# A four-layer graph kernel: attention heads in row layout, in strips of the array, with one pool of banks

### What does this kernel compute?

```python
# x, adj: (32, 256, 256); h = relu(layernorm(x)) ahead of each layer
# layer 0
q, k = split(h @ W_qk.T);  v = h @ W_v.T
w = softmax(sum((q @ k.T) / 8 * adj, -1, keepdims=True), axis=1)
x = x + w * v
# layer 1: 8 heads of 32 columns
q, k, v = (h @ W.T + b for W, b in ((Wq, bq), (Wk, bk), (Wv, bv)))
scores = (q_head @ k_head.T) * 32 ** -0.5 * (adj + adj)
attn = softmax(scores, -1)
x = x + concat(attn @ v_head) @ Wo.T + bo
# layer 2
x = x + (adj @ (h @ W + b)) / adj.sum(-1, keepdims=True)
# layer 3
Xw = h @ Wv + bv;  sj, si = Xw @ aw[:d, 0], Xw @ aw[d:, 0]
alpha = adj * exp(leaky_relu(sj[:, None, :] + si[:, :, None] + ab, 0.2))
T = alpha / (alpha.sum(-1, keepdims=True) + 1e-12)
x = x + relu(h @ Wk[0] + T @ h @ Wk[1] + T @ T @ h @ Wk[2] + bk.sum(0))
```

### Which lines change?

- Scores: q and k stay in SBUF in float32 with the head's 32 columns on 32 partitions. Four heads' scores are made together by matmuls of depth 32 that lie in the four row strips of the array, each head into a bank of its own. The way through DRAM, its split into parts and the stacks are gone.
- After the mask, GpSimd only negates the row maxima (128x2). ScalarE takes exp in row layout, in place, with the row sum as a by-product. TensorE then turns the exp, and ScalarE or VectorE copies the turned block to SBUF.
- Context: the values (128 rows x 32 columns) are stationary, in the four column strips, and the turned exp moves with 256 columns. The result is already turned; the inverse sums are widened, turned and multiplied in. The value bias goes through the output weights once, by a small product at the start.
- All 8 banks are one pool. Each dense product is split into a first step (two of three passes, which need only the high part of one operand) and a second one.
- Layer 3 takes Prelu and one Exp in place of two Exps and a maximum.
- A new order of steps (DUE), with an owner for each step that can go to one of two engines; loads are in the table too; last steps and stores by halves of a graph.

The diff, cut to its core:

```diff
+STRIPS = 4
 LEAST = -3.0e38
 EPS = 1e-5
 
-SCORE_BANKS = 1
-WORK_BANKS = 6 - SCORE_BANKS
+BANKS = 8
 BANK = 512
 
-STACK_RING = 2
-HEAD_RING = 3
-
-
-HEAD_STEPS = ("scores", "masked", "centred", "scores_turn", "probs", "context")
+ROW_RING = 6
+COL_RING = 8
...
+OWNER = {
+    "adj_t": "SSSS", "norm0": "VGGG", "adj_hi": "SSSS", "adj_lo": "VGVG", "split_hi": "SSSVVSSSS",
+    "split_lo": "VGVGGGVGG", "qk0": "SSSS", "norm1": "GGVG", "k1": "SVSS", "q1": "SSVS", "x1_bias": "GGGG",
+    "v1": "SSVS", "pt": "VSVVSSVSSVSVSSSSVSSVSSVVSVSSSSSS", "s_wide": "GGVV", "r": "VSSS", "c_lo": "GGGV",
+    "x2_bias": "VVGV", "norm2": "VVVG", "norm3": "VVGG", "xw1": "VSVV", "alpha": "VGVV", "alpha_lo": "GVGV",
+    "xw0": "SVSS", "y1_lo": "GGVG", "xw0_bias": "VGGG",
+}
...
-            def stack(g, way, dst, parts):
-                for c, part in enumerate(parts):
-                    sp.dma_start(dst[c * HD:(c + 1) * HD, g % STACK_RING].bitcast(F32),
-                                 way[g, part].rearrange("(h e) n -> e h n", e=HD)).then_inc(s_stack[g % STACK_RING], 16)
...
-                if step == "q_leave":
-                    sp.wait_ge(s_q1, g + 1)
-                    sp.dma_start(q_way[g].rearrange("s (t p) n -> p s t n", p=P), left_hl[:, g, :, :, 0:N].bitcast(F32))\
-                        .then_inc(s_q_way[g], 16)
-                if step == "k_leave":
-                    sp.wait_ge(s_k1, g + 1)
-                    sp.dma_start(k_way[g].rearrange("s (t p) n -> p s t n", p=P), right_hl[:, g].bitcast(F32))\
-                        .then_inc(s_k_way[g], 16)
-                if step == "qk_stack":
-                    if g >= STACK_RING:
-
-                        sp.wait_ge(s_scores, H * (g + 1 - STACK_RING))
-                    sp.wait_ge(s_q_way[g], 16)
-                    stack(g, q_way, q_stack, Q_PARTS)
-                    sp.wait_ge(s_k_way[g], 16)
-                    stack(g, k_way, k_stack, K_PARTS)
+                if step == "load_x":
...
-                if step == "centred":
-
-                    pool.wait_ge(s_masked, g * H + h + 1)
-                    slot = (g * H + h) % HEAD_RING
-                    for r in range(NT):
-                        at = slice(r * N, (r + 1) * N)
-                        last = nc.gpsimd.tensor_scalar(masked[:, slot, at], masked[:, slot, at], -1.0,
-                                                       s_top[:, slot, r:r + 1], ALU.mult, ALU.add)
-                    last.then_inc(s_centred, 1)
...
+                if step == "neg":
+                    pool.wait_ge(*done("masked", g, h))
+                    nc.gpsimd.tensor_scalar(s_neg[:, g, h], s_top[:, g, h], -1.0, 0.0, ALU.mult, ALU.add)\
+                        .then_inc(signal(step, g, h), 1)
...
-                if step == "probs":
-                    act.wait_ge(s_scores_t, g * H + h + 1)
-                    if g * H + h >= HEAD_RING:
-                        act.wait_ge(s_context, g * H + h + 1 - HEAD_RING)
-                    nc.scalar.activation(probs[:, (g * H + h) % HEAD_RING], bank_t[:, :], ACT.Exp, scale=-1.0)\
-                        .then_inc(s_probs, 1)
...
+                    if step == name:
+                        act.wait_ge(s_bias_cols, 16 * 3)
+                        if g >= 2:
+                            act.wait_ge(*done("scores", g - 2, 1))
+                        act.wait_ge(*done(name + "_ml", g))
+                        for k in range(KT):
...
+                if step == "exp":
+                    act.wait_ge(*done("neg", g, h))
+                    for r in range(NT):
+                        at = slice(r * N, (r + 1) * N)
+                        last = nc.scalar.activation(row_slot(g, h)[:, at], row_slot(g, h)[:, at], ACT.Exp,
+                                                    bias=s_neg[:, g, h, r:r + 1], accum_out=s_sum[:, g, r, h:h + 1])
+                    last.then_inc(signal(step, g, h), 1)
+                if step == "pt":
+                    at = g * H + h
...
+                    nc.scalar.activation(col_slot(g, h), whole("heads_turn", g, h), ACT.Copy).then_inc(signal(step, g, h), 1)
...
-                if step == "edge_exp":
-
-                    act.wait_ge(s_e_ps, g + 1)
...
+                if step == "e_relu":
+                    act.wait_ge(*done("edge_mm", g))
                     for r in range(NT):
-                        nc.scalar.activation(spare[:, g, 0, r], whole("xw2_mm", g)[:, 0:N], ACT.Exp, bias=e_bias[:, g, r, 0:1])
-                        last = nc.scalar.activation(spare[:, g, 1, r], whole("xw2_mm", g)[:, 0:N], ACT.Exp,
-                                                    bias=e_bias[:, g, r, 1:2], scale=0.2)
-                    last.then_inc(s_e, 1)
+                        last = nc.scalar.activation(spare[:, g, 1, r], whole("edge_mm", g)[:, 0:N], ACT.Prelu,
+                                                    bias=e_bias[:, g, r, 0:1], alpha=0.2)
+                    last.then_inc(signal(step, g), 1)
+                if step == "e_exp":
+                    act.wait_ge(*done("e_relu", g))
+                    nc.scalar.activation(spare[:, g, 1], spare[:, g, 1], ACT.Exp).then_inc(signal(step, g), 1)
...
+                            row_slot(g, h)[:, r * N:(r + 1) * N], scores_ps(g, h)[:, r * N:(r + 1) * N], adj_n[:, g, r, :],
+                            SCALE1, LEAST, ALU.mult, ALU.max, s_top[:, g, h, r:r + 1])
+                    last.then_inc(signal(step, g, h), 1)
...
+                if step == "s_inv":
+                    for all_done in all_of("exp", g, range(H)):
+                        dve.wait_ge(*all_done)
+                    nc.vector.reciprocal(s_inv[:, g], s_sum[:, g]).then_inc(signal(step, g), 1)
+                if step == "s_wide":
+                    dve.wait_ge(*done("s_inv", g))
+                    nc.vector.tensor_copy(rows[:, g].rearrange("p t (h e) -> p (t h) e", e=HD),
+                                          s_inv[:, g].rearrange("p t h -> p (t h)").unsqueeze(2).broadcast_to([P, NT * H, HD]))\
+                        .then_inc(signal(step, g), 1)
...
+                if step == "c":
+                    dve.wait_ge(*done("r", g))
+                    dve.wait_ge(*done("context", g, 1))
+                    nc.vector.tensor_tensor(spare[:, g, 1], halves("context", g, N), rows[:, g], ALU.mult)\
+                        .then_inc(signal(step, g), 1)
...
-            def split_product(dst, lhs, rhs):
-                passes = [(k, p, q) for k in range(KT) for p, q in ((0, 0), (0, 1), (1, 0))]
-                for n, (k, p, q) in enumerate(passes):
-                    last = nc.tensor.matmul(dst, lhs(p, k), rhs(q, k), start=n == 0, stop=n == len(passes) - 1)
+
+
+            LEFT_FIRST = (((0, 0), (0, 1)), ((1, 0),))
+            RIGHT_FIRST = (((0, 0), (1, 0)), ((0, 1),))
+
+            def passes(dst, lhs, rhs, which, first, wide, outputs=(0, 1)):
+                for r in outputs:
+                    todo = [(p, q, k) for p, q in which for k in range(KT)]
+                    for n, (p, q, k) in enumerate(todo):
+                        begins = first and n == 0 and (wide or r == 0)
+                        ends = not first and n == len(todo) - 1 and (wide or r == outputs[-1])
+                        last = nc.tensor.matmul(dst[:, r], lhs(p, k, r), rhs(q, k, r), start=begins, stop=ends)
                 return last
...
                 if step == "scores":
-                    at = g * H + h
-                    if at == 0:
-
-                        pe.wait_ge(s_edge_w, 1)
-                    if h == 0:
-                        pe.wait_ge(s_stack[g % STACK_RING], stacked(g))
-                    if at >= SCORE_BANKS:
-
-                        pe.wait_ge(s_masked, at + 1 - SCORE_BANKS)
+                    pe.wait_ge(*done("q1", g))
+                    pe.wait_ge(*done("k1", g))
                     for r in range(NT):
-                        last = nc.tensor.matmul(bank_s[at % SCORE_BANKS][:, r * N:(r + 1) * N], q_stack[0:DEEP, g % STACK_RING, ORDER[h], r * P:(r + 1) * P],
-                                                k_stack[0:DEEP, g % STACK_RING, ORDER[h], :], start=True, stop=True)
-                    last.then_inc(s_scores, 1)
-                if step == "scores_turn":
-                    at = g * H + h
-                    pe.wait_ge(s_centred, at + 1)
-                    if at > 0:
-                        pe.wait_ge(s_probs, at)
-                    turn(bank_t, lambda r, k: masked[:, at % HEAD_RING, r * N + k * P:r * N + (k + 1) * P]).then_inc(s_scores_t, 1)
+                        for i in range(STRIPS):
+                            at = slice(i * HD, (i + 1) * HD)
+                            last = nc.tensor.matmul(scores_ps(g, h * STRIPS + i)[:, r * N:(r + 1) * N],
+                                                    q_cols[at, g % 2, h, r * P:(r + 1) * P], k_cols[at, g % 2, h, :],
+                                                    start=True, stop=True)
```

(167 more changed lines are left out.)

847 lines of the change are left out of this document (407 added, 440 removed), and 68 rows, old and new, of tables (BANKS, DUE, FIRST_BANK, FREED_BY).

### What does the profiler show before the change?

One profiled execution on the slowest core, in us unless ns is written; L12 is line 12 of the kernel. 1 busy time (PEld: TensorE's weight loads), 2 busy tenths in 40 slices (PEclk: granted clock), 3 DMA queues, 4 the chain that ended last, 5 costly groups with the idle time before them and its releaser, 6 DMA issues.

```text
span 214.6 us, 3404 instructions; the slowest of 8 cores (187.0 to 214.6 us)
## 1 busy us (share of the span) xinstructions
PE 180.5 (84%) x1168; PEld 174.4 (81%) x1168; DVE 124.8 (58%) x465; ACT 73.8 (34%) x143; POOL 89.5 (42%) x135
## 2 busy tenths in 40 slices
PE   0388095796949998999999999999999998799981
PEld 0267094595939987999999999999998997599980
DVE  2286319979945752351465224237588988763475
ACT  2262731335321741132212222122324236775520
POOL 1146652151503593331353332236431315185881
PEclk9999769589996988555575555557999999999997
DMA  4998960005796899700181000000000000000104
GB/s 129 261 246 153 241 96 0 0 3 195 153 262 180 253 184 289 157 0 0 46 210 40 3 2 0 0 0 0 3 0 0 3 2 0 3 0 3 49 2 147
DMA packets 18864, 17.78 MB, mean 83 GB/s; under 512 B 1696, under 2 KB 18720, under 8 KB 18848
## 3 DMA queue, kind: packets, MB, share of 16 engines
q1 hardware_dynamic: 18848, 17.57, 33.0%
HBM read 12.32 MB, written 5.24 MB: 82 GB/s over the span
## 4 chain that ended last, share of the span: by engine, by line
PE 53%; DVE 16%; DMA 13%; SPq 12%; issue 3%; ACT 1%; POOL 1%; DVEq 0%; POOLq 0%; ACTq 0%
PE work L778 20%; PE bank_c L865 15%; PE bank_t L772 9%; DMA k_stack<-k_way 8%; PE bank_s L846 6%; SPq L312 5%; DMA x_odd<-in_L_gnn_bk 4%; PE work L772 2%; SPq L335 2%; DVE stats L618 2%; DVE x_odd L585 2%; DMA q_way<-left_hl 2%; DVE spare L631 1%; DVE spare L585 1%; SPq L306 1%
## 5 line engine op out<-in xcount | busy, mean ns | idle before, releaser
L403 POOL TENSOR_SCALAR heads<-heads,s_top 128x256 f32<-128x256 f32 x64 | 30.2, 483 | 53.6 <-DVE s_top L691 53.5
L865 PEld LDWEIGHTS bank_c<-v_heads,heads 128*128 128x128 f32 x256 | 44.2, 261 | 0.0
L691 DVE CUSTOM_DVE_ANT_0 heads<-bank_s,adj_n 128x256 f32<-128x256 f32 x64 | 24.6, 422 | 32.5 <-PE bank_s L846 32.4
L865 PE MATMUL bank_c<-v_heads,heads 128*128 128x33 f32 x256 | 43.0, 326 | 0.0
L487 ACT ACTIVATE heads<-bank_t 128x512 f32<-128x512 f32 x32 | 19.1, 598 | 56.4 <-PE bank_t L772 56.3
L772 PE MATMUL bank_t<-ident,heads 128*128 128x128 f32 x128 | 28.3, 364 | 0.5 <-ACT heads L487 0.5
L778 PE MATMUL work<-w_v,xt_hl 128*128 128x384 f32 (+1 forms) x96 | 22.0, 399 | 5.8 <-DVE xt_hl L636 5.6
L778 PEld LDWEIGHTS work<-w_v,xt_hl 128*128 128x128 f32 x96 | 20.7, 263 | 6.4 <-DVE xt_hl L636 5.9
L846 PE MATMUL bank_s<-k_stack,q_stack 96*128 96x256 f32 x64 | 20.5, 414 | 4.1 <-DMA k_stack<-k_way 4.1
L772 PEld LDWEIGHTS bank_t<-ident,heads 128*128 128x128 f32 x128 | 21.7, 190 | 0.6 <-POOL heads L403 0.6
L778 PE MATMUL work<-left_hl,right_hl 128*128 128x256 f32 (+1 forms) x144 | 18.8, 285 | 1.2 <-DVE left_hl L721 0.7
(11 more groups left out here) (115 smaller groups left out, 282.9 us busy)
## 6 DMA issues: line engine op xcount, KB each, us to landing
q_stack<-q_way SPq DMA_DIRECT2D x12, 256.0 KB, 5.4
k_stack<-k_way SPq DMA_DIRECT2D x12, 256.0 KB, 7.4
k_way<-right_hl SPq DMA_DIRECT2D x4, 512.0 KB, 3.4
q_way<-left_hl SPq DMA_DIRECT2D x4, 512.0 KB, 8.7
x_even<-in_x SPq DMA_DIRECT2D x4, 256.0 KB, 6.9
adj_n<-in_adj SPq DMA_DIRECT2D x4, 256.0 KB, 6.7
out_x<-x_even SPq DMA_DIRECT2D x4, 256.0 KB, 2.2
spare<-in_L_gnn_Wk SPq DMA_DIRECT2D x2, 256.0 KB, 9.2
```

The lines of the kernel that those rows point to most:

```text
L403: last = nc.gpsimd.tensor_scalar(masked[:, slot, at], masked[:, slot, at], -1.0, s_top[:, slot, r:r + 1], ALU.mult, ALU.add)
L691: last = nc.vector.tensor_tensor_reduce(masked[:, slot, r * N:(r + 1) * N], bank_s[at % SCORE_BANKS][:, r * N:(r + 1) * N], adj_n[:, g, r, :],
L865: last = nc.tensor.matmul(ctx_ps[:, r, h % HG, :], probs[:, at % HEAD_RING, k * N + r * P:k * N + (r + 1) * P], v_heads[:, g, k, ORDER[h], ...
```

### What were the times without the change?

| | |
|---|---|
| time, median of 3 executions | 201.78 us (201.08 to 202.4) |
| profiled execution, span of the slowest core (core 1) | 214.6 us, mean granted clock 0.811 |
| the other cores | 187.0 us (core 6, clock 0.942) to 198.4 us (core 4, clock 0.893) |
| busy on core 1 | PE 180.5, PE weight load 174.4, DVE 124.8, POOL 89.5, ACT 73.8 us |
| chain that ended last, by engine | PE 53%, DVE 16%, DMA 13%, SP's queue 12% |
| chain, by line | products L778 20%, context L865 15%, turns of the heads L772 9%, DMA to k_stack 8%, scores L846 6% |
| DMA | 17.78 MB; 12.32 MB read from and 5.24 MB written to HBM |

### Did it help?

Faster: a run takes 25.0% less time than it did.

The kernel after takes 149.93 us (median of 4 executions, 149.35 to 150.49), the kernel before 202.09 us on the same chip. The ratio is 0.7497, with a 95% interval of 0.7415 to 0.7579: 52 us less.

The account below looks back on a forecast made before the run. The prediction took TensorE as the bound where the change acts and summed 201.8 - 22 (heads) - 6 (DRAM) + 5 (VectorE waits) - 3 (split passes, half stores) = 176, less about 3 for the slowest core: 173 us, between 162 and 185.

Parts of the forecast that it names:

- A head falls from 1.56 to 0.87 us, 22 us in all: TensorE's scores, context and turns: four strips at once cut a head to 0.87 us, saving 22 us over 32 heads.
- The estimate of 0.43 us for a float32 matmul of 256 columns: Scores and context on TensorE: each such matmul takes 0.43 us, and four heads need eight for scores and eight for context.
- The way through DRAM costs 6 us: Transfer of k before the scores, 7.79 us, goes; TensorE filled part with other work, so 6 us are saved.
- Slow cores bring 3 us more: Heads on half-clock cores gain twice as much, pulling the slowest core down by about 3 us more.
- TensorE will wait for VectorE, 5 us back: After the change VectorE's 125 us are close to TensorE's 133, so waits for VectorE give back 5 us.
- Split passes and half stores bring 3 us: Dense products keep their work of 1.44 us for twelve; split passes and half stores save perhaps 3 us.

### Why was the prediction wrong in size?

The forecast was 173 us, 29 us less than before, with a range down to 162; measured were 149.93 us, 52 less. The main cause of the gain is the one that was forecast: the eight matmuls of four heads run at once in four strips of the array, in 1.0 to 1.1 us. With the strips undone they take 3.46 us and the new kernel takes 186.18 us, 36 of the 52 us back. Against the old form of the heads, which was cheaper than one without strips, the heads save 19 us. The other 33 us are what the forecast undervalued: idle time of TensorE and its clock. With the way through DRAM alone taken out of the kernel before, its time fell by 18 us, to 184.16. With each product made to wait for both parts of its operands, the new kernel lost 19 us.

- **A head falls from 1.56 to 0.87 us, 22 us in all.** Right in mechanism, a little large: it fell to 0.96 us, and (1.56 - 0.96) x 32 is 19 us. The estimate of 0.43 us for a float32 matmul of 256 columns held (3.46 us for eight), but four strips at once give a factor of 3.2 to 3.5, not 4.
- **The way through DRAM costs 6 us.** Right for the wait alone: in the kernel before without that way, a core at about the same clock was 5 us faster. The other 13 of the 18 us are, by subtraction, clock, the next point.
- **Slow cores bring 3 us more.** This step failed, mis-sized by some 10 us. The forecast took half clock as something that makes the heads' work on one core count double. But the time is that of the slowest of 8 cores. In the kernel before some core, not always the same one, stayed at half clock for tens of us of the head loop (in the profiled execution core 1 for 58 us, clock 0.811, span 214.6 us), though the records show it 100% busy. The distance from the fastest core before to the slowest was worth 13 us of the 52. In the new kernel the cores end at 146.4 to 148.0 us with clocks of 0.98 to 1.00. Two experiments show what the long stretches hung on. Taking the way through DRAM out of the kernel before brought its time to 184.16 us and its head loop to full clock. Leaving the way in and moving 132 instead of 33 columns in each context matmul, at the same cost of a head (1.58 against 1.57 us), brought 194.52 us and no such stretch over 3.4 us. Why the clock stays down, and once fell again with no wait before it, is open.
- **TensorE will wait for VectorE, 5 us back.** Wrong in sign. VectorE's busy time stayed at 123 us in a span of 148, and still TensorE's idle time fell, from 32.4 to 18.3 us on the same core (the fastest before); its waits for VectorE alone fell from 10.5 to 1.9 us.
- **Split passes and half stores bring 3 us.** This step failed too: the forecast gave the term 3 us with no row for it. With each product's first step made to wait for the low part too, the new kernel took 169.34 us, 19 us more, and TensorE idled for 32.6 us. A low part takes VectorE 0.68 us behind the high part, and VectorE is 83% busy in the new kernel. In the kernel before, TensorE's waits for low parts were 6.2 us on its fastest core, and on that core of the new one they are gone. So at most some 6 us of the 52 can come from those waits directly; the 19 us are what the new order loses without the early start, and what it would bring in the old order was not tried.

With the measured sizes in the sum, 19 us for the heads, 5 for the way through DRAM and 13 for the slow cores, the time comes to 165 us. The 15 us that are left show on one core, the fastest before, whose span fell by 39 us: 24.9 of busy time (19 for the heads, the rest not taken apart) and 14.1 of idle time, half of it in the start between 20 and 60 us. The experiments' effects do not add up to 52, since each one undoes one part in an order made for all of them. How much of the start's 7 us is due to the new order of loads was left open: in the kernel before without the way through DRAM, moving VectorE's edge products and then ScalarE's late weight copies behind other steps left the time at 185.27 and 183.91 us. The common pool of eight banks, the half stores and the cheaper layer 3 were not tried alone.

### What carries over to other kernels?

Where several small matmuls of depth or width 32 stand side by side, put them into different strips; here that gave a factor of 3.2 to 3.5, not 4. When the time is that of the slowest of several cores, look at every core's clock before you sum durations of one of them: here the cores of one kernel ended up to 28 us apart, and a sum over the fastest one would have missed 13 of the 52 us. And if two engines prepare the operands of a product one after the other, let the product begin with the passes that need only the first one.

### What did the runs show of the hardware?

- A matmul stream with 100% busy records can stay at 1.2 GHz: 58 us in the head loop of core 1 before, in stretches of 24 and 34 us, the second of which began with no idle time ahead of it. With 132 in place of 33 moving columns in the context matmuls, no stretch in that loop was longer than 3.4 us.
- Four times as many moving columns behind the same 128x128 float32 weight load cost 0.90 instead of 0.81 us for a head's 8 records, and the whole head 1.58 instead of 1.57 us.
- A float32 matmul of 256 columns on the whole array takes 0.43 us at full clock (16 records for 8 matmuls in 3.46 us), a float32r one 0.12 us (1.44 us for twelve).
- With TensorE 87 to 88% busy on all 8 cores, the granted clock stayed at 0.98 to 1.00.
